# The last feed-forward net of a two-layer AdaLN model: the low half of h one unit late, the next batches' preparation in smaller pieces

**Trace summary.** How to read it: one execution, slowest core, us unless ns; L and a number is a source line. 1 busy time by engine, 2 the same in 40 slices (tenths; PEclk the granted TensorE clock), 3 DMA queues, 4 the chain that set the end, 5 groups by cost and what they waited for, 6 DMA issues and landing times. The chain is left out here.

```text
span 1768.7 us, 38277 instructions
## 1 busy us (share of the span) xinstructions
PE 1649.2 (93%) x13186; PEld 1426.2 (81%) x13186; DVE 1124.5 (64%) x2920; ACT 751.9 (43%) x1617; POOL 732.5 (41%) x667
## 2 busy tenths in 40 slices
PE   4799999999999999968679999999999999997897
PEld 1599999999999999954558888888888888886686
DVE  4456666566566665574746666666666666667776
ACT  3343334343434344343524444444444444443654
POOL 2255555555555555652532222222222222227454
PEclk8799999999999999989889999999999999998898
DMA  4200000000000000020001111111111111110001
GB/s 159 113 21 20 19 19 19 19 19 19 19 19 19 19 19 19 4 67 1 20 19 44 44 43 43 43 43 43 43 43 43 43 43 43 43 32 19 0 13 36
DMA packets 41828, 60.20 MB, mean 34 GB/s; under 512 B 6025, under 2 KB 32429, under 8 KB 41521
## 3 DMA queue, kind: packets, MB, share of 16 engines
q1 hardware_dynamic: 41776, 59.54, 11.4%
HBM read 40.64 MB, written 2.10 MB: 24 GB/s over the span
## 5 line engine op out<-in xcount | busy, mean ns | idle before, releaser
L1944 POOL TENSOR_TENSOR c_v<-c_v_raw,c_wv_and_bv 128x512 f32<-128x512 f32 x64 | 81.1, 1267 | 485.7 <-ACT c_v_raw L1773 485.6
L1791 ACT ACTIVATE c_probs<-c_masked_scores,c_minus_max_scaled,rrms 128x256 f32<-128x256 f32 x256 | 151.0, 591 | 105.1 <-DVE c_minus_max_scaled L1894 105.1
L1880 DVE TENSOR_TENSOR c_attnT_lo<-c_ps,c_attnT_hi 128x512 fp32r<-128x512 f32 x64 | 44.3, 692 | 194.5 <-ACT c_attnT_hi L1807 194.5
L103 PE MATMUL a_ps<-a_w_hi,hTh 128*128 128x256 f32 x512 | 149.8, 293 | 8.3 <-POOL a_w_lo L718 8.3
L105 PE MATMUL a_ps<-a_w_hi,hTl 128*128 128x256 f32 x512 | 142.9, 279 | 0.0
L104 PE MATMUL a_ps<-a_w_lo,hTh 128*128 128x256 f32 x512 | 142.9, 279 | 0.0
L643 DVE TENSOR_TENSOR a_k<-a_ps,a_sig_kv 128x512 f32<-128x512 f32 x64 | 44.3, 692 | 148.4 <-ACT a_sig_kv L597 148.4
L597 ACT ACTIVATE a_sig_kv<-a_ps 128x512 f32<-128x512 f32 x128 | 76.6, 598 | 131.4 <-PE a_ps L105 131.4
L1681 PE MATMUL c_ps<-c_kT_wrapped,c_qT 128*64 128x256 f32 x1024 | 125.8, 388 | 1.4 <-DVE c_kT_wrapped L1847 1.4
L1669 PE MATMUL c_ps<-c_wv_and_bv,hTf 128*128 128x128 f32 x1024 | 126.2, 277 | 0.0
L1669 PEld LDWEIGHTS c_ps<-c_wv_and_bv,hTf 128*128 128x128 f32 x1024 | 120.8, 194 | 0.0
(11 more groups left out here) (344 smaller groups left out, 5059.7 us busy)
## 6 DMA issues: line engine op xcount, KB each, us to landing
w_landing<-in_w SPq DMA_DIRECT2D x16, 512.0 KB, 3.1
c_v_from_half<-c_v SPq DMA_DIRECT2D x64, 128.0 KB, 2.2
then_keys_norm_and_first<-in_w SPq DMA_DIRECT2D x16, 384.0 KB, 3.0
c_v_from_half<-c_v SPq DMA_DIRECT2D x64, 96.0 KB, 2.2
then_keys_norm_and_first<-in_wqk SPq DMA_DIRECT2D x2, 2056.0 KB, 9.9
BR<-in_wmod SPq DMA_DIRECT2D x2, 1536.0 KB, 9.7
then_keys_norm_and_first<-in_w_ffn SPq DMA_DIRECT2D x16, 192.0 KB, 2.4
wo_landing<-in_wo SPq DMA_DIRECT2D x16, 128.5 KB, 2.1
```

Source lines behind the costliest of these rows:

```text
L103: pe.matmul(out, lh, rh, start=start, stop=False)
L1791: act.activation(pr[:, t, :], Sm[:, t, :], ACT.Exp, bias=nmq[:, t:t + 1], scale=rr[:, 2, b * T + t:b * T + t + 1], accum_out=den[:, b % 2, ...
L1944: pool.tensor_tensor(v[:, b % 2], v0[:], bcast(wvb[:, D:D + P], 1, T), ALU.add).then_inc(s_v, 1)
```

**Starting point.**

| | before |
|---|---|
| median of 3 runs | 1771.01 us (1770.38 to 1772.39) |
| profiled execution | 1770.73 us, span 1768.7 us |
| TensorE busy over the span | 1649.2 us (93%) |
| VectorE / ScalarE / GpSimd busy | 1124.5 / 751.9 / 732.5 us |
| first projection of this net | starts at 1642.85 us |
| last h of this net formed | 1753.24 us, 0.70 us long |

**Reference program.**

```python
h = _layernorm(x, axis=-1) * (1 + cb) + sb
...
wq_gu = ternary_quant(w_gate_up)            # 2048 x 256
gu = jnp.einsum('bsd,hd->bsh', x, wq_gu)    # x is the h above
gate, up = jnp.split(gu, 2, axis=-1)
h = jax.nn.silu(gate) * up                  # 1024 wide
hn = rms_norm(h)
wq_p = ternary_quant(w_proj)                # 256 x 1024
return jnp.einsum('bsh,dh->bsd', hn, wq_p)
...
x = x + gb * _L1_ffn_ref(h, ...)
```

**Change tried.** The low half of unit n-1 (`h_low`) is computed on VectorE behind the h of unit n, where it stood in unit n itself, between h and the next silu. The gain, the residual add and the statistics of the last batch, one piece of four tiles each, become two pieces of two tiles in different units. The high and low halves of the features (`high`, `low`) are computed per half of the features, the normalising of batch 1 moves from before unit 0 into units 0 and 1, and the transposes to features move from units 1, 5 and 12 to 3, 8 and 16. TensorE waits for each half of the features by itself. A one-element sigmoid is issued on ScalarE before the first normalising. The last adds to x are split in two as well.

```diff
-    g["x_ready"] = lambda b: (s_x, b + 1)
+    g["x_ready"] = lambda b: (s_x, 2 * (b + 1))
+    halves = {0: (1, 0, 2), 1: (1, 2, 4), 2: (2, 0, 2), 6: (2, 2, 4), 11: (3, 0, 2), 12: (3, 2, 4)}
+    highs = {4: (1, 0), 5: (1, 1), 9: (2, 0), 10: (2, 1), 17: (3, 0), 18: (3, 1)}
+    lows = {5: (1, 0), 6: (1, 1), 10: (2, 0), 12: (2, 1), 18: (3, 0), 20: (3, 1)}
...
         def project(n):
-            if f == 0:
-                pe.wait_ge(s_th, b + 1)
-                pe.wait_ge(s_tl, b + 1)
             reach(pe, s_h, n - 1)
             for i in range(2):
                 for kt in range(KT):
+                    if f == 0 and i == 0:
+                        pe.wait_ge(s_th, KT * b + kt + 1)
+                        pe.wait_ge(s_tl, KT * b + kt + 1)
...
             if n == 1:
-                to_features(1)
                 pe.wait_ge(s_ca, 4)
-            if n == 5:
-                to_features(2)
-            if n == 12:
-                to_features(3)
+            if n in (3, 8, 16):
+                to_features((3, 8, 16).index(n) + 1)
...
         ternary(2)
+        act.activation(sig[:, 0, 0:1], cn[:, CO:CO + 1], ACT.Sigmoid)
         normalise(0)
...
-        high(0)
+        high(0, 0)
+        high(0, 1)
         ternary(5)
-        normalise(1)
...
-                if m in (1, 2):
-                    normalise(2, 2 * (m - 1), 2 * m)
-                if m in (0, 4, 11):
-                    modulate((0, 4, 11).index(m) + 1)
-                if m in (1, 5, 12):
-                    high((1, 5, 12).index(m) + 1)
-                if m in (6, 7):
-                    normalise(3, 2 * (m - 6), 2 * (m - 5))
+                if m in halves:
+                    normalise(*halves[m])
+                if m in (3, 7, 15):
+                    modulate((3, 7, 15).index(m) + 1)
+                if m in highs:
+                    high(*highs[m])
...
+        def h_low(m):
+            dve.wait_ge(s_hi, m + 1)
+            reach(dve, s_out, m - SLOTS + 1)
+            dve.tensor_tensor(lo[:, m % SLOTS, :], hh[:, m % 2, :], hi[:, m % SLOTS, :].bitcast(F32),
+                              ALU.subtract).then_inc(s_lo, 1)
...
             dve.tensor_tensor(hh[:, n % 2, :], ps[:, 2 * (n % 2) + 1, :], gg[:], ALU.mult).then_inc(s_h, 1)
+            if n:
+                h_low(n - 1)
...
-            dve.wait_ge(s_hi, n + 1)
-            reach(dve, s_out, n - SLOTS + 1)
-            dve.tensor_tensor(lo[:, n % SLOTS, :], hh[:, n % 2, :], hi[:, n % SLOTS, :].bitcast(F32),
-                              ALU.subtract).then_inc(s_lo, 1)
-            if n in (1, 5, 12):
-                modulate((1, 5, 12).index(n) + 1)
-            if n == 2:
-                gain(B - 1)
-            if n == 3:
-                residual(B - 1)
-            if n == 4:
-                dve.wait_ge(s_xr, 1)
-                statistics(B - 1)
+            if n in (3, 8, 16):
+                modulate((3, 8, 16).index(n) + 1)
+            if n in (1, 2):
+                gain(B - 1, n - 1)
+            if n in (4, 5):
+                residual(B - 1, n - 4)
+            if n in (6, 7):
+                dve.wait_ge(s_xr, n - 5)
+                spread(B - 1, n - 6)
+            if n == 10:
+                moments(B - 1)
+        h_low(len(units) - 1)
...
-            if n in (2, 6, 13):
-                low((2, 6, 13).index(n) + 1)
-            if n == 4:
+            if n in lows:
+                low(*lows[n])
+            if n == 10:
                 scales(B - 1)
...
             if f == NF - 1 and b:
-
-                t = slice((b - 1) * T, b * T)
-                pool.wait_ge(s_sc, b * T)
-                pool.tensor_tensor(x[:, t, :], x[:, t, :], acc[:, t, :], ALU.add).then_inc(s_x, 1)
+                residual(b - 1, 0)
+            if f == 0 and b > 1:
+                residual(b - 2, 1)
+        residual(B - 2, 1)
```

More of the change, by code:

```diff
@@ L2155, in modulate, with high @@
                            bias=modT[:, 12, b:b + 1], scale=modT[:, 14, b:b + 1]).then_inc(s_ha, 1)
[L2157 to L2160, removed]
+        def high(b, k):
+            act.wait_ge((s_ha, s_hd)[k], b + 1)
+            act.copy(hTh[:, k, cols(b)], hTf[:, k, cols(b)]).then_inc(s_th, 1)
         ternary(0)
         ternary(2)
+        act.activation(sig[:, 0, 0:1], cn[:, CO:CO + 1], ACT.Sigmoid)
         normalise(0)
@@ L2207, in ternary, with pair, gain, residual @@
             dve.tensor_copy(lots[n][0], lot_bank(n)).then_inc(s_cd, 1)
[L2209 to L2214, removed]
+        def pair(b, i):
+            return slice(b * T + 2 * i, b * T + 2 * i + 2)
+        def gain(b, i):
+            t = pair(b, i)
+            dve.tensor_tensor(acc[:, t, :], acc[:, t, :], bcast(BR[:, 3, b, :], 1, 2), ALU.mult).then_inc(s_xg, 1)
+        def residual(b, i):
+            t = pair(b, i)
+            dve.wait_ge(s_xg, i + 1)
+            dve.tensor_tensor(x[:, t, :], x[:, t, :], acc[:, t, :], ALU.add).then_inc(s_xr, 1)
+        def spread(b, i):
+            for t in range(b * T + 2 * i, b * T + 2 * i + 2):
+                dve.bn_stats(st[:, t, :], x[:, t, :]).then_inc(s_st, 1)
         def statistics(b):
-            for t in range(b * T, b * T + T):
-                dve.bn_stats(st[:, t, :], x[:, t, :]).then_inc(s_st, 1)
+            spread(b, 0)
+            spread(b, 1)
+            moments(b)
+        def moments(b):
             dve.wait_ge(s_st, (b + 1) * T)
@@ L2229, in modulate, with low @@
                               ALU.mult, ALU.add).then_inc(s_hd, 1)
-        def low(b):
-            dve.wait_ge(s_th, b + 1)
-            dve.tensor_tensor(hTl[:, :, cols(b)], hTf[:, :, cols(b)], hTh[:, :, cols(b)].bitcast(F32),
+        def low(b, k):
+            dve.wait_ge(s_th, KT * b + k + 1)
+            dve.tensor_tensor(hTl[:, k, cols(b)], hTf[:, k, cols(b)], hTh[:, k, cols(b)].bitcast(F32),
                               ALU.subtract).then_inc(s_tl, 1)
+        def h_low(m):
[3 more added lines that the diff above has]
+                              ALU.subtract).then_inc(s_lo, 1)
         dve.tensor_copy(identb[:], cn[:, CI:CI + P]).then_inc(s_id, 1)
@@ L2241, in _ @@
         modulate(0)
-        low(0)
+        low(0, 0)
+        low(0, 1)
         statistics(2)
@@ L2283, in _ @@
             scale(B - 1, t)
[L2284 to L2287, removed]
+        dve.wait_ge(s_x, 2 * (B - 1))
+        for i in range(2):
+            t = pair(B - 1, i)
+            dve.wait_ge(s_sc, (B - 1) * T + 2 * (i + 1))
+            dve.tensor_tensor(x[:, t, :], x[:, t, :], acc[:, t, :], ALU.add).then_inc(s_x, 1)
     @block.gpsimd
@@ L2302, in scales, with low, residual @@
             pool.tensor_tensor(nm[:, t], ng[:, t], rl[:, t], ALU.mult).then_inc(s_nm, 1)
-        def low(b):
-            pool.wait_ge(s_th, b + 1)
-            pool.tensor_tensor(hTl[:, :, cols(b)], hTf[:, :, cols(b)], hTh[:, :, cols(b)].bitcast(F32),
+        def low(b, k):
+            pool.wait_ge(s_th, KT * b + k + 1)
+            pool.tensor_tensor(hTl[:, k, cols(b)], hTf[:, k, cols(b)], hTh[:, k, cols(b)].bitcast(F32),
                                ALU.subtract).then_inc(s_tl, 1)
+        def residual(b, i):
+            t = slice(b * T + 2 * i, b * T + 2 * i + 2)
+            pool.wait_ge(s_sc, (b + 1) * T)
+            pool.tensor_tensor(x[:, t, :], x[:, t, :], acc[:, t, :], ALU.add).then_inc(s_x, 1)
         for b in range(B - 1):
```

**Forecast.** TensorE and VectorE together bound the net; gains of 7.5, 3.3, 1.7 and 0.6 us make 13.1 us, less a 2.5 us stall: 10.6 us net, so 1760.5 us, range 1756 to 1766.

**Outcome.** The kernel needs nearly the same time, 0.45% less.

The changed kernel took 1763.68 us (median of 6 runs, 1761.4 to 1766.83) where the kernel before took 1771.07 us in the same comparison: a ratio of 0.9955, with a 95% interval of 0.9945 to 0.9965. That is 7.4 us faster, 3.1 us less than forecast and inside the range.

A forecast was written before the change was run, and what follows sets the result against it.

The forecast's parts named there:

- The main cause: On VectorE between h and its low half: forming the low half one unit late removes nearly all 17.0 us of waiting.
- The small pieces: On VectorE: pieces of half size fit into the room won by the late low half, some 0.5 us a unit.
- The stalls and the clock: TensorE's eight stalls waiting for h, 7.5 us, disappear, and with them 3.3 us of lowered clock behind two of them.
- The end of the net: At the last unit, h comes sooner after its projection: an estimated gain of 1.7 us.
- The start: First projection begins with half the features, but the early sigmoid's table load delays normalising: an estimated gain of 0.6 us.
- The stall ahead of unit 8: Batch 1's second low half stands on GpSimd behind unit 6, close ahead of unit 8: a stall of some 2.5 us.
- The low half against GpSimd: On VectorE, the late low half often meets GpSimd's sum of squares, costing VectorE room but not TensorE; no size given.
- The way to the slower side: Late low half meets GpSimd every unit, VectorE grows over 1 us a unit, TensorE waits again: 1777 us; chance 0.02.

**Why the prediction was right in its time, and where its reasons missed.**

The forecast was 1760.5 us from 1771.0 us, faster by 10.6 us; measured were 1763.7 us, faster by 7.4 us. The direction and the main mechanism held. Three steps did not: what the smaller pieces are worth, what is gained at the start, and what a stall ahead of unit 8 costs.

**The main cause: VectorE no longer waits for ScalarE between h and its low half.** This step was right. The kernel before with this one edit, the low half formed one unit late, took 1760.54 us against 1772.03 us, a ratio of 0.9939 (0.9922 to 0.9956), and so carries the whole gain by itself. Before, VectorE stood idle 17.0 us in 28 waits there; afterwards not at all. TensorE's wait for h fell from 7.5 us to 1.0 us in the changed kernel, and to 2.8 us with that one edit alone.

**The small pieces: not needed, and not shown to help.** The prediction let the pieces of half size fit into the room that VectorE wins. The whole pieces fit as well: with them and the late low half the kernel took 1760.5 us, with the small pieces, the late low half and the features' halves one unit sooner 1760.4 us. In the profile with the whole pieces TensorE waits 2.8 us for h in three stalls, and no window in the middle of the net shows a lowered clock. With the small pieces but the low half back in its own unit the kernel took 1774.25 us, 1.0012 (1.0002 to 1.0022) of before, with 6.6 us of waits for h. That run doesn't price the pieces' size, though: it also holds a stall of 3.1 us ahead of unit 8, which the kernel before does not have and which goes with the new places of the features' halves, and a lowered clock behind it, by the rows of its profile some 5.8 us together as an estimate. Nor were the small pieces tried with the halves one unit sooner and without the early sigmoid, so a gain of some 1 us from their size can't be excluded: from the first projection to the end it is 114.5 us with the whole pieces and 113.4 us with the small ones, in one profile each. And a piece of half the size is not half the time when it waits for GpSimd: halves of the gain took 1.80 us each, where the whole gain took 2.35 us before.

**The stalls and the clock: right in kind.** Forecast were 7.5 us of stalls and 3.3 us of lowered clock behind them (the parts named for it, 1.3, 1.2 and about 1 us, give 3.5 us). The stalls gave 6.5 us. Before, the granted clock was 0.57 and 0.60 in the two windows of 4 us from 1660.9 and 1704.9 us, together 4 x 0.43 + 4 x 0.40 = 3.3 us; afterwards, in the first of two profiles of the changed kernel, it was 1.00 from 1652 to 1748 us. In the second it fell at another place, around the stall ahead of unit 8.

**The end of the net: right.** From the start of the last projection's last matmul to the last h it was 1753.24 - 1750.20 = 3.04 us before and 1745.47 - 1743.87 = 1.60 us after, 1.4 us where 1.7 us was forecast.

**The start: missed, 0.6 us forecast and nothing found.** The first projection begins 10.21 us behind the cast of the identity before, and 10.25 and 11.18 us in the two profiles of the changed kernel. TensorE now waits for half of the features only, but the one-element sigmoid that was put early on ScalarE brings a table load of 1.28 us ahead of the first normalising. Without that sigmoid it is 8.75 us in both profiles. Before, the load ran while TensorE was already projecting.

**The stall ahead of unit 8: right in size, its consequence left out.** Unit 8 is the first of batch 1, and TensorE waits there for the low half of batch 1's features from GpSimd. Forecast was 2.5 us and measured 2.2 us, plus 0.2 us for the first half. The sum took it as a stall alone. In one of two profiles of the changed kernel, and in one of two of the kernel without the early sigmoid, the clock fell to half behind it; the latter pair of profiles puts that at 2.8 us. Moving the halves of batch 1's features one unit sooner took the stall away, and the kernel took 1760.36 us, its four runs within 1.5 us, where six runs of the changed kernel spread over 5.4 us. All ten runs of the changed kernel took 1761.4 us or more, all four of that one 1761.03 us or less. Beside the 1763.3 to 1763.7 us of the changed kernel the median is 3 us lower. These medians come from different comparisons, in which the kernel before differed by up to 1.0 us, and the intervals of the ratios, 0.9917 to 0.9951 and 0.9945 to 0.9965, still touch. That the features' halves as first placed cost about 3 us in the median is therefore likely, while the stall itself and its 2.2 us are shown.

**The low half against GpSimd: right, a small price.** Its mean rose from 849 to 918 ns, 2.2 us over 32 units. The way to the slower side, a collision in every unit costing over 1 us each, did not come. Why the pieces suffer and silu and h do not: by the Trainium skill, "SBUF — State Buffer", section "Who interferes with whom", a VectorE instruction with two SBUF inputs contends with a GpSimd instruction that reads SBUF; the shared ports are an exclusive lock, and the order of issue decides which of the two waits. The trace agrees: the half gain, with two SBUF inputs, takes 1.80 us behind a 1.28 us operation and 0.68 us without one, while silu and h, which read one input from PSUM, keep means of 0.68 and 0.69 us.

**The sum as measured.** Within the net, 6.5 + 3.3 + 1.4 - 2.4 - 0.5 (a new wait for the transposes of batch 1) = 8.3 us of the 10.2 us found in the first profile; 1.9 us are not assigned, 0.3 us of it behind the last h. That this net comes so near to the forecast 10.6 us is in part luck of the execution: in the second profile, with the clock at half behind unit 8's stall and a later start, the net took 130.1 us, 6.0 us less than before. Ahead of the net the first profile ended 2.1 us later than that of before. The instructions there are the same, and one and the same kernel (the one without the early sigmoid) had its cast of the identity at 1632.82 us in one profile and at 1634.65 us in another. Executions differ by that much there. Both profiles of the changed kernel had it late, at 1634.7 and 1634.8 us, and the kernel before with the late low half alone had it at 1632.21 us; whether the program itself has a share in that stays open.

**What to carry to other kernels.**

When an engine waits in each iteration for another's short step, take up the result one iteration later before anything else is cut or moved: here that single reordering was worth at least as much as the whole set of edits. Then measure whether smaller pieces are still wanted, since a piece that meets an operation of the other engine pays the wait each time: 1.80 us for each half here, 2.35 us for the whole. A stall of 2 us that is shown once in a trace has to be priced with the clock behind it, and a wide spread of run times is a hint that the clock falls only in some executions.

**What the runs showed of the hardware that was not expected.**

- The same stall of TensorE, 2.21 us long at the same place of the program, was followed by the granted clock at 0.50 in two profiles and at 1.00 in two others. The drop cost 2.8 us.
- The one-element sigmoid costs ScalarE its table load of 1.28 us and 0.20 us. At the place where it was put, the first projection came 9.7 to 11.2 us behind the cast of the identity in four profiles, and 8.75 us in the two without it.
- GpSimd takes longer in its turn: the low half of half the features took it 1.75 us when it began during VectorE's low half and 1.31 us at another place, and the small power of 128x4 took 1.02 us in the kernel before and up to 1.48 us in the changed one.
